# Attention: sums over four key tiles, and the own score put out of the maximum on VectorE

## What was changed

GpSimd adds, for four of the fifteen pairs (0, 3, 6 and 9), the following pair to it, so that TensorE sums four key tiles in one call: 11 calls in place of 15, at key tiles that a table gives. A new semaphore counts these sums. The diagonal of the maxima is put out by VectorE, which adds a tile of -3e38 on the diagonal to the 128 columns in PSUM, waits for that, and then reduces the bank; the products for it on TensorE go. Those of the scores stay.

```diff
--- before.py
+++ after.py
@@ -1041,6 +1041,13 @@
     BANKS = 3
     SPLIT = 7
     EARLY = ES
+    FOURS = (0, 3, 6, 9)
+    SUM_AT = {0: 10, 2: 11, 3: 16, 5: 18, 6: 22, 8: 24, 9: 28, 11: 29, 12: 30, 13: 31, 14: 31}
+    USES = len(SUM_AT)
+
+    def uses_before(i):
+
+        return sum(h < i for h in SUM_AT)
     QH = T // 2
     QUARTERS = [slice(HD * n, HD * (n + 1)) for n in range(P // HD)]
     GROUPS = [(qh, s, slice(HD * (2 * qh + s), HD * (2 * qh + s + 1))) for qh in range(2) for s in range(2)]
@@ -1048,6 +1055,7 @@
     ident = sb("ident", [P, P])
     identb = sb("identb", [P, P], BF16)
     identm = sb("identm", [P, P], BF16)
+    out_of = sb("out_of", [P, P])
     ones = sb("ones", [P, HD])
     k_main = sb("k_main", [QR, 2, L], F16)
     k_max = sb("k_max", [3 * HD, 2, L], F16)
@@ -1078,6 +1086,7 @@
     max_scores = sem("max_scores")
     max_taken = sem("max_taken")
     max_final = sem("max_final")
+    own_out = sem("own_out")
     split_steps = sem("split_steps")
     parts_turned = sem("parts_turned")
     parts_copied = sem("parts_copied")
@@ -1085,6 +1094,7 @@
     ex_ready = sem("ex_ready")
     v_used = sem("v_used")
     es_ready = sem("es_ready")
+    four_ready = sem("four_ready")
     es_used = sem("es_used")
     o_copied = sem("o_copied")
     o_stored = sem("o_stored")
@@ -1205,18 +1215,29 @@
                 assert count[0] == SPLIT
 
             def add_pair(turn, i):
-                pair = turn * PAIRS + i
+                last = i - ES if i >= ES else i - ES + PAIRS
+                base = turn if i >= ES else turn - 1
                 pool.wait_ge(ex_ready, turn * NKT + (2 * i + 2))
-                pool.wait_ge(es_used, pair + 1)
+                if last in SUM_AT:
+                    pool.wait_ge(es_used, base * USES + (uses_before(last + 1) + USES))
+                else:
+                    pool.wait_ge(four_ready, base * len(FOURS) + (FOURS.index(last - 1) + 1 + len(FOURS)))
                 e = 2 * i % EX
                 g.tensor_tensor(es[:, i % ES], ex[:, e], ex[:, e + 1], ALU.add).then_inc(es_ready, 1)
+
+            def add_four(turn, i):
+
+                pool.wait_ge(es_ready, turn * PAIRS + (i + 2 + EARLY))
+                g.tensor_tensor(es[:, i % ES], es[:, i % ES], es[:, (i + 1) % ES], ALU.add).then_inc(four_ready, 1)
 
             g.memset(unit[:], -1.0 / SHIFT_UNIT)
             g.memset(none[:], 0.0)
             g.memset(mp[:], 0.0).then_inc(split_steps, SPLIT)
             g.memset(es[:], 0.0).then_inc(es_ready, EARLY)
+            g.memset(mrow[:, 1], 0.0).then_inc(four_ready, len(FOURS))
             pool.wait_ge(split_steps, SPLIT)
             pool.wait_ge(es_ready, EARLY)
+            pool.wait_ge(four_ready, len(FOURS))
             split_shift(0)
             with pool.Fori(0, G) as gi:
                 for c in range(KC):
@@ -1224,6 +1245,8 @@
                         if i == (NKT - LEAD) // 2:
                             split_shift(gi * KC + c + 1)
                         add_pair(gi * KC + c, i)
+                        if i - 1 in FOURS:
+                            add_four(gi * KC + c, i - 1)
 
         @block.scalar
         def _(act):
@@ -1242,10 +1265,15 @@
         def _(dve):
             v = nc.vector
 
-            def take_max(tau, par, u):
+            def take_max(tau, par, u, c):
 
                 slot = slot_of(u)
                 dve.wait_ge(max_scores, UNITS * tau + u + 1)
+                if u // (2 * QT) == c:
+                    q = u % QT
+                    own = ps_m[:, slot % BANKS, q * P:(q + 1) * P]
+                    v.tensor_tensor(own, own, out_of[:], ALU.add).then_inc(own_out, 1)
+                    dve.wait_ge(own_out, 2 * QT * tau + u % (2 * QT) + 1)
                 v.tensor_reduce(mx[:, par, u // (2 * QT), u % (2 * QT):u % (2 * QT) + 1], ps_m[:, slot % BANKS], AX.X, ALU.max)\
                     .then_inc(max_taken, 1)
 
@@ -1274,20 +1302,21 @@
             dve.wait_ge(w_loaded, 16)
             v.tensor_copy(identb[:], ident[:]).then_inc(set_up, 1)
             v.tensor_scalar(identm[:], ident[:], OWN_OUT, None, ALU.mult).then_inc(set_up, 1)
+            v.tensor_scalar(out_of[:], ident[:], OWN_OUT, None, ALU.mult).then_inc(set_up, 1)
             v.memset(ex[:], 0.0).then_inc(v_used, EX)
-            v.memset(mrow[:], 0.0).then_inc(es_used, EARLY)
-            dve.wait_ge(set_up, 4)
+            v.memset(mrow[:, 0], 0.0).then_inc(es_used, USES)
+            dve.wait_ge(set_up, 5)
             dve.wait_ge(v_used, EX)
-            dve.wait_ge(es_used, EARLY)
+            dve.wait_ge(es_used, USES)
             for u in range(UNITS):
                 if u == TURN_AT:
                     copy_parts(0)
-                take_max(0, 0, u)
+                take_max(0, 0, u, 0)
             last_max(0, 0)
             for u in range(2 * LEAD):
                 if u == TURN_AT:
                     copy_parts(1)
-                take_max(1, 1, u)
+                take_max(1, 1, u, 1)
             with dve.Fori(0, G) as g:
                 for c in range(KC):
                     turn = g * KC + c
@@ -1295,13 +1324,13 @@
                         for m in range(2):
                             u = 2 * (k + LEAD) + m
                             if u < UNITS:
-                                take_max(turn + 1, (c + 1) % 2, u)
+                                take_max(turn + 1, (c + 1) % 2, u, (c + 1) % KC)
                             else:
                                 if u - UNITS == TURN_AT:
                                     copy_parts(turn + 2)
                                 if u == UNITS:
                                     dve.wait_ge(max_final, turn + 1)
-                                take_max(turn + 2, c % 2, u - UNITS)
+                                take_max(turn + 2, c % 2, u - UNITS, (c + 2) % KC)
                             if u == UNITS - 1:
                                 last_max(turn + 1, (c + 1) % 2)
                             if k == 0 and m == 0:
@@ -1339,10 +1368,6 @@
                 for rows in QUARTERS:
                     ins = t.matmul(ps_m[rows, slot % BANKS], q_st[c % QB][0:3 * HD, s, q * P + rows.start:q * P + rows.stop],
                                    k_max[:, s, kc * T:(kc + 1) * T], start=True, stop=True)
-                if kc == c:
-                    for rows in QUARTERS:
-                        ins = t.matmul(ps_m[rows, slot % BANKS, q * P:(q + 1) * P], identm[:, rows], identb[:],
-                                       start=False, stop=True, skip_group_check=True)
                 ins.then_inc(max_scores, 1)
 
             def turn_parts(tau):
@@ -1387,7 +1412,10 @@
 
             def sums(turn, i):
 
-                pe.wait_ge(es_ready, turn * PAIRS + (i + 1 + EARLY))
+                if i in FOURS:
+                    pe.wait_ge(four_ready, turn * len(FOURS) + (FOURS.index(i) + 1 + len(FOURS)))
+                else:
+                    pe.wait_ge(es_ready, turn * PAIRS + (i + 1 + EARLY))
                 for qh, s, rows in GROUPS:
                     ins = t.matmul(ps_o[rows, QH:T], ones[:], es[:, i % ES, s, qh * QH:(qh + 1) * QH],
                                    start=False, stop=False, skip_group_check=True)
@@ -1446,8 +1474,9 @@
                         if k == 1:
                             values(turn, g + 1, 0)
                             values(turn, g + 1, 1)
-                        if k % 2 and k > 1:
-                            sums(turn, (k - 3) // 2)
+                        for i in SUM_AT:
+                            if SUM_AT[i] == k:
+                                sums(turn, i)
                         if k >= NKT - 2:
                             last_sums(k)
 
```

## The computation

```python
attn = jnp.einsum('bhnd,bhmd->bhnm', q, k) * scale
diag_mask = jnp.eye(N, dtype=attn.dtype) * jnp.asarray(-1000000000.0, attn.dtype)
attn = attn - diag_mask
attn = jax.nn.softmax(attn / temperature[0], axis=-1)
out = jnp.einsum('bhnm,bhmd->bhnd', attn, v)
```

## Where the time went without the edit

| what | before |
|---|---|
| time, median of 3 runs | 6994.47 us (6991.35 to 6995.05) |
| time of the profiled execution | 6998.04 us, span 6996.2 us |
| TensorE (PE) busy over the span | 6273.7 us (90%) |
| VectorE (DVE) busy over the span | 5545.6 us (79%) |
| ScalarE (ACT) busy over the span | 3817.1 us (55%) |
| GpSimd (POOL) busy over the span | 3960.8 us (57%) |
| 4000 to 4500 us (attention): busy PE, DVE, ACT, POOL | 492.25, 420.93, 342.35, 354.17 us |
| granted clock of TensorE in that stretch | 0.99 of full speed |

### One profiled run, no edit

The page is one execution under the profiler, slowest core; times in us unless marked ns, Lnnn a source line. Parts: engine busy times, 40 slices in busy tenths (PEclk is TensorE's granted clock), DMA queues, the critical chain, the costliest instruction groups (busy, mean ns, idle before and its releaser), DMA issues. The chain is left out here.

```text
span 6996.2 us, 189373 instructions
## 1 busy us (share of the span) xinstructions
PE 6273.7 (90%) x70396; PEld 3713.7 (53%) x70396; DVE 5545.6 (79%) x8020; ACT 3817.1 (55%) x4278; POOL 3960.8 (57%) x2298
## 2 busy tenths in 40 slices
PE   4888888988887989999999999999999999787894
PEld 1333333333333435666666666666666666444684
DVE  5999999999997458888888888888888888555332
ACT  3555554555553435667676666666766676333120
POOL 1656656656654005767677676776767677233217
PEclk9998999999998988999999999999999999766897
DMA  2222222222222660010100101010010100422344
GB/s 90 79 76 77 79 77 76 82 73 76 83 74 78 186 179 9 11 39 9 41 9 18 32 9 39 11 33 17 16 33 11 39 9 23 145 98 93 122 130 144
DMA packets 239555, 441.80 MB, mean 63 GB/s; under 512 B 36012, under 2 KB 149584, under 8 KB 238147
## 3 DMA queue, kind: packets, MB, share of 16 engines
q1 hardware_dynamic: 226370, 396.23, 17.8%
q0 software_dynamic: 12288, 33.57, 1.4%
HBM read 311.89 MB, written 117.78 MB: 61 GB/s over the span
## 5 line engine op out<-in xcount | busy, mean ns | idle before, releaser
L1249 DVE TENSOR_REDUCE at_mx<-at_ps_m 128x1 f32<-128x512 f32 x4184 | 2784.9, 691 | 519.4 <-PE at_ps_m L1340 436.2
L1239 ACT ACTIVATE at_ex<-at_ps_s,score_scale 128x1024 f32<-128x1024 f32 x2048 | 2276.1, 1114 | 1124.0 <-PE at_ps_s L1366 839.9
L1212 POOL TENSOR_TENSOR at_es<-at_ex 128x1024 f32<-128x1024 f32 x960 | 2281.3, 2378 | 936.2 <-ACT at_ex L1239 933.2
L1340 PE MATMUL at_ps_m<-at_k_max,at_q 96*32 96x512 f16 x16736 | 1814.7, 387 | 27.3 <-DVE at_identm L1276 17.3
L584 POOL TENSOR_TENSOR l_st<-l_st,l_bcb 128x1024 f32<-128x1024 f32 x512 | 1203.9, 2351 | 883.7 <-DVE l_last L485 567.0
L1366 PE MATMUL at_ps_s<-at_q,at_k_main 99*32 99x512 f16 x16392 | 1360.0, 381 | 23.0 <-issue 23.0
L1382 PE MATMUL at_ps_o<-at_ex,at_v 128*32 128x256 f32 x16384 | 1326.6, 381 | 13.1 <-issue 13.1
L507 DVE TENSOR_TENSOR_SCAN l_st<-l_dec,l_last,l_psd 128x512 f32<-128x512 f32 x1024 | 1249.2, 1259 | 1.5 <-ACT l_dec L392 1.3
L674 PE MATMUL l_psy<-l_st,l_ident 128*128 128x512 f32 x2064 | 1005.5, 636 | 231.5 <-POOL l_st L584 230.5
L674 PEld LDWEIGHTS l_psy<-l_st,l_ident 128*128 128x128 f32 x2064 | 409.4, 203 | 807.1 <-issue 490.1
L1340 PEld LDWEIGHTS at_ps_m<-at_k_max,at_q 96*32 96x32 f16 x16736 | 605.5, 95 | 357.9 <-DVE at_mx L1249 64.9
(11 more groups left out here) (262 smaller groups left out, 5440.5 us busy)
## 6 DMA issues: line engine op xcount, KB each, us to landing
l_bcb<-bc_rows SPq DMA_DIRECT2D x259, 512.0 KB, 3.7
at_v<-v_rows SPq DMA_DIRECT2D x36, 512.0 KB, 4.4
et_xt<-x_sorted SPq DMA_DIRECT2D x72, 256.0 KB, 2.8
y_sorted<-et_yo SPq DMA_DIRECT2D x72, 256.0 KB, 2.1
v_rows<-qkv_vt SPq DMA_DIRECT2D x64, 256.0 KB, 2.9
at_k_max<-k_parts SPq DMA_DIRECT2D x108, 128.0 KB, 2.8
at_k_main<-k_parts SPq DMA_DIRECT2D x108, 128.0 KB, 2.8
at_q<-q_parts SPq DMA_DIRECT2D x198, 64.0 KB, 2.0
```

The costliest lines, as they stand in the source:

```text
L1212: g.tensor_tensor(es[:, i % ES], ex[:, e], ex[:, e + 1], ALU.add).then_inc(es_ready, 1)
L1239: nc.scalar.activation(ex[:, k % EX], ps_s[:, k % 2], ACT.Exp, scale=scale_col).then_inc(ex_ready, 1)
L1249: v.tensor_reduce(mx[:, par, u // (2 * QT), u % (2 * QT):u % (2 * QT) + 1], ps_m[:, slot % BANKS], AX.X, ALU.max)\
L1340: ins = t.matmul(ps_m[rows, slot % BANKS], q_st[c % QB][0:3 * HD, s, q * P + rows.start:q * P + rows.stop], k_max[:, s, kc * T:(kc + 1) * ...
```

## A guess before measuring

TensorE was taken to set the attention stage's pace: 52.0 us a turn less 2.2 us gave 49.8 us, and waits for GpSimd and VectorE raised it to about 51.5 us, 32 us off in all: 6962 us, range 6895 to 7035 us.

## Measured

Run time went down by 0.62%.

The kernel after takes 6950.27 us (median of four runs, 6949.84 to 6954.15) against 6994.76 us before; the ratio is 0.9938, with a 95% interval of 0.9921 to 0.9956. That is 44.5 us less. The profiled execution took 6950.47 us, its span is 6948.7 us.

The account below looks back on a forecast made before the run.

Parts of the forecast that it names:

- TensorE loses 2.2 us a turn: TensorE, attention stage: fewer sums calls save 1.73 us a turn, own-score products 0.5 us; 142 us over the stage.
- GpSimd's loop: GpSimd's attention turn: 19 additions, small split steps and 2.8 us to the next turn's first pair, 49.8 us in all.
- the split steps: GpSimd's seven small split steps in an attention turn, put at about 1.9 us.
- the way back: From the start of the last pair's sums call to the next turn's first pair on GpSimd, 2.8 us.
- The waits behind VectorE's additions: Attention stage: eight VectorE units take 1.0 us each, slower than TensorE supplies them; TensorE stands about 1.6 us a turn.
- the 0.45 us that I took the three banks to hide: Attention maxima: three banks hide some 0.45 us of VectorE's lag behind TensorE.
- They partly cover each other: TensorE's waits for VectorE and GpSimd overlap where both fall in one attention turn; about 51.5 us a turn expected.
- the slow side: Attention turn: waits of 1.6 and about 1.1 us add up, 52.5 us, kernel 7026 us; chance of over 0.2% slower 0.28.

## Review

### Why the prediction was right, and where its sum was off

The forecast was 6962 us with a range of 6895 to 7035 us; the kernel takes 6950.3 us, 44.5 us less than before, where 32 us less were forecast. It was right in the way and nearly in the size, but 18 us of the gain have a cause that the forecast didn't have, and without them the change would have been worth 27 us. That the total came so near owes something to luck.

**The main cause of the measured outcome.** The sums over four key tiles take TensorE's load down by 1.73 us a turn, and GpSimd's added work gives most of it back. With the sums alone changed the kernel took 6965.9 us, 28 us less than before, where four saved calls of 0.43 us in 64 turns would be 111 us. GpSimd then works without a pause through nearly the whole turn, and its loop of 50.5 us sets the turn, against 51.0 us before. That GpSimd sets it is shown by cutting its four new additions to one of the two heads: nothing else was changed, and the time fell from 6950 to 6886 us. Of these 64 us, 28 us lie in the six turns of each pass away from the jump, 50.60 to 50.01 us each; the rest lies around the jump, where the clock was at half speed for 17.1 in place of 44.4 us. The other part of the outcome, 18 us of the 44.5, comes from where the attention loop stands in TensorE's program: with nothing but 64 idle products more ahead of the loop, which put its start back to the old place, the kernel after took 6968.0 us. So at the old place the change is worth 27 us (6995 to 6968.0). The kernel before with 64 such products more took 6967.3 us, 17 us above the kernel after; in neither of them does TensorE stop a second time behind the jumps, as it does in the kernel before, but their loops start at different places, and behind the jumps the clock was at half speed for 13.7 us in the one and 44.4 us in the other.

**TensorE loses 2.2 us a turn: right.** With GpSimd's new additions halved and none on VectorE, six of the eight turns of the loop take 48.81 us on average against 51.01 us before, 2.20 us less. So what was removed had been on the path. The forecast set it against the wrong turn, though: it took 2.2 us from the average of 52.0 us and came to 49.8 us for TensorE. That average holds the 55 us turns around the loop's jump; in the others TensorE's need is 51.0 less 2.2, which is 48.8 us.

**GpSimd's loop: right in kind, 0.7 us too short.** I put it at 49.8 us, 19 additions and the split steps plus 2.8 us back to the next turn's first pair. It measures 50.5 us. The forecast called that just TensorE's own need; against TensorE's 48.8 us GpSimd is 1.7 us a turn too slow, and this is why most of the 2.2 us was lost. With GpSimd's new additions halved the turn fell only to 50.0 us, because VectorE's waits stood behind it. The additions (2.38 us) and the way back (2.87 us) were right; I left out that GpSimd waits 0.78 us between the first and the second pair of a turn for the exponentials of the next two key tiles. The Trainium skill, in "GPSIMD Engine Reference", section "Elementwise — side-by-side cycle accounting", gives 4497 ns for an addition of 2048 fp32 elements and a cost that goes by the element; this trace agrees: 2377 ns for 1024 and, with the four new additions cut to one head, 1282 ns on average for 512, which carried on in a straight line would give an estimated 4.57 us for 2048.

**The waits behind VectorE's additions: real, about 1.0 and not 1.6 us a turn, and hidden.** I charged each addition with 0.28 us and 0.07 us for its wait; the addition takes 0.29 us, and a unit with it 0.93 us where I had 1.0 us. No run measures by itself the 0.45 us that I took the three banks to hide. What the waits cost depends on what else sets the turn. With GpSimd's load cut, taking the additions out brought 6886 down to 6822 us, 1.0 us a turn on average and 1.2 us in six of the eight turns of a pass. With GpSimd's loop in place it brought nothing: at the same place of the code, 6965.9 us with the own score on TensorE and 6968.0 us with it on VectorE. And with the sums as before, moving the own score to VectorE lengthened the six turns from 51.03 to 51.43 us. So the half of the change that moves the own score does not gain anything by its work; it takes 0.5 us a turn off TensorE and puts 0.9 us or more of waits in its place.

**"They partly cover each other": right.** The two waits do not add up, which is why the kernel didn't end on the slow side. The forecast of 51.5 us a turn took VectorE's waits for the last word, on top of the 49.8 us; in truth GpSimd's loop sets the turn. GpSimd's loop was taken too short against TensorE's need and VectorE's waits too long, and that the two met at a gain of about half a microsecond is luck. The six turns away from the jump lost 0.41 us each (51.01 to 50.60 us).

**What the forecast left out: the turn after the loop's jump.** It took all 64 turns as alike. The first of each eight took 55.0 us before and 51.9 us after, 22.5 us less over the eight passes. That is not work saved: with the loop's code back at its old place it took 54.9 us again, in the kernel after. Behind each jump of the kernel before TensorE stopped a second time, 17.8 us over the seven jumps, and the granted clock fell to 1.2 GHz for 61.4 us in all. With 64 idle products more ahead of the loop the second stop was gone, the stops at the jumps took 19.7 in place of 26.3 us in all, and the clock was low for 13.7 us.

### What to carry to other kernels

Before work goes from the busiest engine to one that is 70% busy, add up that engine's whole loop, with the way back from its last operation to its first and the data that it waits for on the way; if this loop comes out as long as the busiest engine's, the gain ends there. Before a difference of half a per cent in a kernel with a runtime loop is put down to an edit, compare the turn just after the jump with the others, or run the old kernel with the same number of instructions more or fewer ahead of the loop, and read the granted clock over some 10 us behind the jump, which a mean over hundreds of microseconds hides.

### What the runs showed of the hardware

The place of a loop's code in TensorE's program was worth 28 us in 7000 (6995 to 6967.3 us) with more work and no edit in the loop. The jump back stopped TensorE's issue for 2.6 to 5.1 us in these kernels. In the kernel before, in the one with the sums alone and in the kernel after with 64 products put ahead of its loop, a second stop of 1.0 to 3.6 us followed behind each of the seven jumps, always just before the 32nd weight load of the loop; in the other five kernels there was none at that load. So 64 products ahead of the loop, each with its weight load, make it vanish or bring it back. The Trainium skill, in "Runtime: NRT & Kernel Launch", section "Instruction fetch mechanics", states that instructions are fetched in blocks of 16 KiB (256 instructions) and that a taken branch to a block not held stops the engine until it has come. The same section calls the crossing of a block's edge mostly hidden. A stop at each jump, and a second one at a fixed instruction that depends on the place of the code, would fit fetches of two blocks, with the second one not hidden; but by that rule 128 instructions are half a block, and the edge would only move by half a block; behind the jumps of the kernel before with its code moved, a pause of 0.91 us stood in one pass of seven and nothing longer. No run here shows a fetch itself or the size of a block, so the mechanism stays open; shown is that the place alone sets it.

The granted clock of TensorE can fall behind a loop's jump. Behind stops of 3.1 to 4.1 us at the jump it fell to 1.2 GHz every time in the kernels before and after, for 3.4 to 10.2 us; behind stops of 2.6 to 3.1 us, in the kernel before with its code moved, it fell four times of seven, for 3.4 us. In the 10 us behind the first jump TensorE started 128 and 132 products with the fall, and 184 without it. A mean of 0.99 over 500 us doesn't show this. No run changes the clock alone, so its share in the times is not separated from that of the stops; as an estimate, half of the 61.4 us at half speed, some 30 us, is the most that it can have cost the kernel before.

An addition on 128 columns in PSUM that has to be finished before the reduction of the same bank costs VectorE 0.93 - 0.66 = 0.27 us more than a maximum by itself (seven in a row took 4.59 us in the same trace, 0.66 us each). The reduction starts 0.33 us after the addition, 0.04 us after its end. No run does without the wait between the two, so what the wait alone costs is not shown.
